# Perceiver block: rows of ones loaded by DMA, negated maxima split on GpSimd, no filler products at the seven group boundaries

### What does this kernel compute?

```python
x = x + _L0_xattn_ref(_layernorm(x), ctx_1024, ctx_1024, Wq, bq, Wk, bk, Wv, bv, Wo, bo, mask)
...
def _L0_xattn_ref(query, key, value, Wq, bq, Wk, bk, Wv, bv, Wo, bo, mask):
    H, D = (16, 8)
    q = (query @ Wq.T + bq).reshape(Bt, St, H, D).transpose(0, 2, 1, 3)
    k = (key @ Wk.T + bk).reshape(Bt, -1, H, D).transpose(0, 2, 1, 3)
    v = (value @ Wv.T + bv).reshape(Bt, -1, H, D).transpose(0, 2, 1, 3)
    scores = jnp.einsum('bhqd,bhkd->bhqk', q, k) / math.sqrt(D)
    scores = jnp.where(mask, scores, neg_inf)
    attention = jax.nn.softmax(scores, axis=-1)
    out = jnp.einsum('bhqk,bhkd->bhqd', attention, v)
    return out.transpose(0, 2, 1, 3).reshape(Bt, St, E) @ Wo.T + bo
```

### Which lines change?

The rows of ones become an input in DRAM, and two DMAs put them on rows 32 to 34 and 96 to 98 of K6, right behind the loads at the start; the two memsets go, and with them the wait of the 96 transfers for them. TensorE waits for the two DMAs before its first `scores`. VectorE only reduces the negated maxima; GpSimd makes the four steps of the split, with a wait after each, between its rescaling of the context (first two groups) or after it. The filler products of the seven boundaries go; the one set at unit 1 stays. The load of bpj and the store count on semaphores that exist already.

```diff
--- before.py
+++ after.py
@@ -355,7 +355,7 @@
 
 
         L = {n: sem("ld_" + n) for n in
-             ("x", "w0", "ctx0", "ctx1", "ctx2", "ctx3", "c32", "c16", "mq", "mt", "ms", "m1", "rows", "w1", "wl", "bpj", "wout", "wbig")}
+             ("x", "w0", "ctx0", "ctx1", "ctx2", "ctx3", "c32", "c16", "mq", "mt", "ms", "m1", "rows", "w1", "wl", "wout", "wbig", "ones")}
         dve_step = sem("dve_step")
         ln_var = sem("ln_var")
         ln_rstd = sem("ln_rstd")
@@ -474,11 +474,13 @@
             sp.dma_start(u8t, A["mask_t"]).then_inc(L["mt"], 16)
             sp.dma_start(rows[:, :], A["rows"].partition_broadcast(P).rearrange("p a n -> p (a n)"))\
                 .then_inc(L["rows"], 16)
+            for j in range(2):
+                r = 64 * j + MAX_ROWS
+                sp.dma_start(K6[r:r + 3].rearrange("p h b k -> p (h b k)").bitcast(F32), A["ones"][3 * j:3 * j + 3])\
+                    .then_inc(L["ones"], 16)
 
             sp.wait_ge(st("k_split"), 8)
             for hp in range(PAIRS0):
-                if hp in (0, 2):
-                    sp.wait_ge(st("ones"), 2 + hp // 2)
                 for i, (kp, _) in enumerate(TERMS):
                     for j in range(2):
                         r = 64 * j + TERM_ROWS[i]
@@ -491,21 +493,21 @@
             sp.wait_ge(st("cscale"), 8)
             sp.dma_start(w1[:, :], A["w1"]).then_inc(L["w1"], 16)
             sp.dma_start(wl[:, :], A["wl"]).then_inc(L["wl"], 16)
-            sp.dma_start(bpj[:, :], A["bpj"]).then_inc(L["bpj"], 16)
+            sp.dma_start(bpj[:, :], A["bpj"]).then_inc(L["wl"], 16)
 
             reached(sp, "kv_dead")
             n_out = o2["outT"][1]
             sp.dma_start(wbig[:, 0:n_out], A["w2"][:, 0:n_out]).then_inc(L["wout"], 16)
             sp.dma_start(wbig[:, n_out:n2], A["w2"][:, n_out:n2]).then_inc(L["wbig"], 16)
             reached(sp, "x_final")
-            sp.dma_start(out.rearrange("b t d -> t b d"), x[:, :, :]).then_inc(st("stored"), 16)
-            sp.wait_ge(st("stored"), 16)
+            sp.dma_start(out.rearrange("b t d -> t b d"), x[:, :, :]).then_inc(L["x"], 16)
+            sp.wait_ge(L["x"], 32)
 
 
         @block.gpsimd
         def _(pool):
 
-            one_pair = float(np.array([0x3F803F80], np.uint32).view(np.float32)[0])
+
             pool.memset(halves[:, :], -0.5).then_inc(st("halves"), 1)
             pool.memset(eps_col, LN_EPS).then_inc(st("eps"), 1)
             pool.wait_ge(st("halves"), 1)
@@ -515,16 +517,7 @@
                 pool.tensor_tensor(rstd[:, :], ve[:, :], halves[:, 0:2], ALU.pow).then_inc(ln_rstd, 1)
 
             pool.memset(V9[:, :, :, :, 8:9].rearrange("p b c h d -> p (b c h) d"), 1.0).then_inc(st("ones"), 1)
-            pool.wait_ge(st("ones"), 1)
-
-            pool.memset(K6[:, 0:2].rearrange("p h b k -> p (h b k)").bitcast(F32), one_pair).then_inc(st("ones"), 1)
-            pool.wait_ge(st("ones"), 2)
             ln(0)
-            pool.wait_ge(ln_rstd, 1)
-            pool.memset(K6[:, 2:PAIRS0].rearrange("p h b k -> p (h b k)").bitcast(F32), one_pair)\
-                .then_inc(st("ones"), 1)
-
-            pool.wait_ge(st("ones"), 3)
             pool.wait_ge(L["mq"], 16)
             pool.tensor_scalar(maskq[:, :], u8q, -1.0, BIG, ALU.add, ALU.mult).then_inc(mark("maskq"), 1)
             reached(pool, "maskq")
@@ -547,13 +540,34 @@
                 pool.dma_start(MTs[64 * j:64 * j + 64].rearrange("p c q -> p (c q)"),
                                MT[64 - 64 * j:128 - 64 * j].rearrange("p c q -> p (c q)")).then_inc(L["ms"], 16)
 
+            part = [tiny16[:, :].rearrange("p (h k) -> p h k", h=4)[:, :, i] for i in range(3)]
+
+            def split_maxima(n):
+
+                pool.wait_ge(st("nm_max"), n + 1)
+                if n:
+                    pool.wait_ge(st("nm_psum"), n)
+                pool.tensor_copy(part[0], nm0[:, :]).then_inc(st("nm_split"), 1)
+                pool.wait_ge(st("nm_split"), 4 * n + 1)
+                pool.tensor_tensor(nr0[:, :], nm0[:, :], part[0], ALU.subtract).then_inc(st("nm_split"), 1)
+                pool.wait_ge(st("nm_split"), 4 * n + 2)
+                pool.tensor_copy(part[1], nr0[:, :]).then_inc(st("nm_split"), 1)
+                pool.wait_ge(st("nm_split"), 4 * n + 3)
+                pool.tensor_tensor(part[2], nr0[:, :], part[1], ALU.subtract).then_inc(st("nm_split"), 1)
+                pool.wait_ge(st("nm_split"), 4 * n + 4)
+
+            split_maxima(0)
             for n in range(8):
+                if n == 4:
+                    split_maxima(1)
                 s = slice(n * 512, (n + 1) * 512)
                 pool.wait_ge(st("crs"), n + 1)
                 pool.tensor_tensor(ctxT[:, s], ctxT[:, s], cvar[:, n, :], ALU.mult).then_inc(st("cscale"), 1)
                 pool.wait_ge(st("cscale"), n + 1)
                 pool.tensor_scalar(ctxT[:, s], ctxT[:, s], W0("lnxw"), W0("lnxb"), ALU.mult, ALU.add)\
                     .then_inc(st("cn_ready"), 1)
+            for n in range(2, GROUPS):
+                split_maxima(n)
             ln(1)
 
             pool.wait_ge(st("pv_done"), ITEMS)
@@ -986,7 +1000,7 @@
             for n in range(4, 6):
                 context_mean(n)
             pe.wait_ge(st("cen_0"), 4)
-            pe.wait_ge(st("ones"), 3)
+            pe.wait_ge(L["ones"], 32)
 
             def scores(w):
 
@@ -1006,7 +1020,7 @@
                 mm.then_inc(st("s1_ready"), 1)
 
             def neg_max(n):
-                pe.wait_ge(st("nm_split"), n + 1)
+                pe.wait_ge(st("nm_split"), 4 * n + 4)
                 if n == 0:
                     reached(pe, "pv_clear")
                 elif n >= 2:
@@ -1021,10 +1035,8 @@
 
                 n, cc = t // GUNITS, t % GUNITS
                 g, b = n // 2, n % 2
-                if t == 1 or t and cc == 0:
-                    if t > 1:
-                        pe.wait_ge(st("exp0"), 2 * t - 1)
-                    keep_busy(P2_BANKS[2 * t % 3], 4)
+                if t == 1:
+                    keep_busy(P2_BANKS[2], 4)
                 if cc == 0:
                     pe.wait_ge(st("nm_rows"), 2 * n + 2)
                 if t >= 1:
@@ -1134,7 +1146,7 @@
             pe.matmul(PS[:, 3, 0:256], W1("gq"), xT[:, :], start=True, stop=True)
             pe.matmul(PS[:, 3, 256:512], W1("gk"), xT[:, :], start=True, stop=True).then_inc(mark("qk_psum"), 1)
             pe.wait_ge(st("g1_ready"), 1)
-            pe.wait_ge(L["wl"], 16)
+            pe.wait_ge(L["wl"], 32)
             for b in range(B):
                 mm = pe.matmul(PS[:, b, :], g1[0:DK, 0, b * P:(b + 1) * P], wl[:, 0:SLOTS], start=True, stop=True)
             mm.then_inc(mark("f_psum"), 1)
@@ -1534,7 +1546,6 @@
                 if e + 2 <= E1:
                     up(e + 2)
                 if e == 2:
-                    pe.wait_ge(L["bpj"], 16)
                     reached(pe, "gateT_ready")
                     for b in range(B):
                         mm = pe.matmul(PS[:, 5, b * P:(b + 1) * P], gateT[0:E1, b * P:(b + 1) * P], bpj[:, :],
@@ -1657,14 +1668,8 @@
                     return
                 v.wait_ge(st("s1_used"), CHUNKS * (n + 1))
                 if n:
-                    v.wait_ge(st("nm_psum"), n)
-                step(v.tensor_reduce(nm0[:, :], mx0[:, n % 2], AX.X, ALU.max, negate=True))
-                part = [tiny16[:, :].rearrange("p (h k) -> p h k", h=4)[:, :, i] for i in range(3)]
-                step(v.tensor_copy(part[0], nm0[:, :]))
-                step(v.tensor_tensor(nr0[:, :], nm0[:, :], part[0], ALU.subtract))
-                step(v.tensor_copy(part[1], nr0[:, :]))
-                v.tensor_tensor(part[2], nr0[:, :], part[1], ALU.subtract).then_inc(st("nm_split"), 1)
-                v.wait_ge(st("nm_split"), n + 1)
+                    v.wait_ge(st("nm_split"), 4 * n)
+                v.tensor_reduce(nm0[:, :], mx0[:, n % 2], AX.X, ALU.max, negate=True).then_inc(st("nm_max"), 1)
 
             def sums_out(n):
 
@@ -2153,6 +2158,7 @@
                               a["L1_ffn_Wfc"].transpose(1, 0, 2).reshape(P, -1),
                               ktile(a["L1_ffn_Wproj"].reshape(-1, D))], 1),
         "c32": c32, "c16": c16,
+        "ones": np.full((6, PAIRS0 * B * KEYS // 2), 0x3F803F80, np.uint32).view(np.float32),
     }
     nc = _bacc.Bacc("TRN2", target_bir_lowering=False, num_devices=1)
     arrays = {f"in_{k}_dram": np.ascontiguousarray(v) for k, v in arrays.items()}
```

### Where does the old version spend its time?

The page is one execution under the profiler, slowest core; times in us unless marked ns, Lnnn a source line. Parts: engine busy times, 40 slices in busy tenths (PEclk is TensorE's granted clock), DMA queues, the critical chain, the costliest instruction groups (busy, mean ns, idle before and its releaser), DMA issues. The chain is left out here.

```text
span 607.3 us, 11584 instructions
## 1 busy us (share of the span) xinstructions
PE 529.2 (87%) x4570; PEld 322.3 (53%) x4570; DVE 377.4 (62%) x921; ACT 316.7 (52%) x614; POOL 142.4 (23%) x99
## 2 busy tenths in 40 slices
PE   3598878888889799988989878999996999968897
PEld 0362334444445367858555534667553556625697
DVE  4875768787832757886576776553766654484411
ACT  1474757676773733352176555443783745155443
POOL 7630460000000112237255540000773000020000
PEclk9699979898999999998799989999999999999899
DMA  8044444500000000000000000000000000250000
GB/s 323 26 71 110 99 98 105 216 3 2 3 2 2 1 1 1 1 0 2 1 1 0 1 1 1 1 1 3 1 0 1 2 1 2 86 243 1 2 1 9
DMA packets 4357, 21.59 MB, mean 36 GB/s; under 512 B 1080, under 2 KB 1600, under 8 KB 3280
## 3 DMA queue, kind: packets, MB, share of 16 engines
q1 hardware_dynamic: 4144, 20.34, 11.0%
q0 software_dynamic: 160, 0.52, 0.5%
HBM read 13.91 MB, written 0.13 MB: 23 GB/s over the span
## 5 line engine op out<-in xcount | busy, mean ns | idle before, releaser
L1653 DVE CUSTOM_DVE_ANT_0 mask<-PS,maskq 128x512 bf16<-128x512 f32 x128 | 82.7, 688 | 32.0 <-PE PS L1003 28.4
L693 ACT ACTIVATE mask<-PS 128x512 f32<-128x512 f32 x128 | 74.3, 596 | 30.1 <-PE PS L1045 24.6
L583 POOL TENSOR_TENSOR tiny<-tiny,halves 128x8 f32<-128x8 f32 x34 | 55.7, 1638 | 94.1 <-DVE tiny L1819 94.0
L515 POOL TENSOR_TENSOR tiny<-tiny,halves 128x2 f32<-128x2 f32 x10 | 7.3, 728 | 210.3 <-DVE tiny L1568 210.3
L1942 DVE CUSTOM_DVE_ANT_0 R<-PS,mask 128x512 f32<-128x512 f32 (+1 forms) x60 | 33.8, 608 | 30.2 <-PE PS L1325 30.0
L921 PE MATMUL PS<-c 128*128 128x512 bf16 x170 | 42.8, 393 | 10.2 <-ACT mask L693 7.0
L1325 PE MATMUL PS<-R 64*128 64x512 f32 (+1 forms) x160 | 41.2, 603 | 3.8 <-DVE tiny L1942 3.6
L1061 PE MATMUL PS<-mask,R 128*9 128x128 f32 x1024 | 41.9, 279 | 0.0
L765 ACT ACTIVATE R<-PS 128x512 f32<-128x512 f32 x34 | 20.3, 597 | 38.0 <-PE PS L1242 36.3
L1352 PE MATMUL PS<-R 128*64 128x128 f32 x544 | 38.5, 280 | 0.1
L1352 PEld LDWEIGHTS PS<-R 128*64 128x64 f32 x544 | 28.9, 136 | 17.3 <-ACT R L817 7.9
(11 more groups left out here) (332 smaller groups left out, 1048.2 us busy)
## 6 DMA issues: line engine op xcount, KB each, us to landing
R<-R SPq DMA_DIRECT2D x96, 64.0 KB
R<-in_w_dram SPq DMA_DIRECT2D x1, 4608.0 KB, 13.9
w<-in_w_dram SPq DMA_DIRECT2D x1, 2989.5 KB, 12.1
w_ctx<-in_ctxT_dram SPq DMA_DIRECT2D x4, 512.0 KB, 7.7
rows<-in_rows_dram SPq DMA_DIRECT2D x1, 996.0 KB, 12.3
c<-in_c_dram SPq DMA_DIRECT2D x1, 656.5 KB, 10.2
w<-in_c_dram SPq DMA_DIRECT2D x1, 576.0 KB, 10.9
R<-R POOLq DMA_DIRECT2D x2, 256.0 KB, 6.3
```

Of the source, the lines that this page charges most:

```text
L583: pool.tensor_tensor(rnk1[:, n % 2, :], ssk1[:, n % 2, :], halves[:, 0:8], ALU.pow).then_inc(st("krn"), 1)
L693: act.activation(PT0[:, i % 3, :], PS[:, P2_BANKS[i % 3], :], ACT.Exp).then_inc(st("exp0"), 1)
L1653: v.tensor_tensor_reduce(junk[:, i % 2, :], PS[:, P1_BANKS[i % 3], :], maskq[:, c * 512:(c + 1) * 512], 1.0, LOWEST, ALU.add, ALU.max, mx0 ...
```

### How long did it take before?

| what | us |
|---|---|
| time, median of 3 | 605.02 |
| profiled execution: its time / its span | 609.07 / 607.3 |
| busy: PE, DVE, ACT, POOL | 529.2, 377.4, 316.7, 142.4 |
| loads, span 0 to 20 us | 269 and 261 GB/s in the two halves, 0 after |
| granted TensorE clock, 10 to 20 and 20 to 30 us | 0.64, 0.68 |
| granted TensorE clock in stretches of 14 us, 62 to 174 us | 1.00, 0.76, 1.00, 0.90, 0.98, 0.99, 0.88, 1.00 |
| unit to unit inside a group (starts of `scores_T` products at 93.14 ... 96.02 us) | 1.44 |
| GpSimd, small ones: pow on 128x2, memset on 128x1 | 0.70, 0.10 |

### Faster or slower?

Faster: a run takes 3.7% less time than it did.

The changed kernel takes 583.78 us (median of 4 runs, 580.84 to 585.93) beside 605.28 for the kernel before (median of 4): ratio 0.9634, 95% interval 0.9599 to 0.9669, a gain of 21.5 us (20 to 24 by the interval). The profiled execution took 580.84 us, span 578.8; that of before 609.07, so the two spans lie 28.5 us apart, 7 us more than the medians.

A forecast was written before the change was run, and what follows sets the result against it. VectorE, stalled by the memset, sets the pace at the start; at boundaries a serial chain with fillers on the path. 9.5 + 6.8 + 3 = 19.3 us, 605.0 to 585.7 us; expected 586, range 578 to 595.

The forecast's parts named there:

- The first step: At the start: GpSimd's large memset (10.03 to 20.37 us) holds VectorE's normalisation, 10.51 us, and everything behind it.
- The term for the start: At the start: without the memset VectorE goes on near 10.4 us, gaining 9.5 us of the 10.1.
- The term for the fillers: At seven boundaries: the fillers after the exponential are all on the path, 7 x 0.97 = 6.8 us.
- The term for the split: At seven boundaries: split on GpSimd brings the turn 0.3 to 0.6 us sooner, 7 x 0.4 = 3 us.
- The strongest way to a slower end: Through most groups: without fillers the clock could stay low, about 45 us over 60 units, giving 625 us; slower: 0.04.

### Why was the prediction right, and which terms were mis-sized?

The prediction gave 586 us, 578 to 595, faster; measured 583.8 instead of 605.3, 21.5 us less. Three causes of like size make that gain. By the traces the start without the stall is worth 9.1 us, the split of the maxima on GpSimd 8.1 and the absent fillers 6.2; timed alone they gained 6.3, 9.5 and 9.5 us, each uncertain by 2 to 3.

The first step, that a large GpSimd memset of the rows of ones held VectorE's first normalisation for 10 us and all behind it, was right: with only the memset started after the normalisation, and nothing else touched, the kernel took 597.0 us instead of 605.9. In the trace the two `tensor_scalar` took 0.60 us instead of 10.51. Which instructions are held was not in the prediction: beside that memset the `scalar_tensor_tensor` out of PSUM and the `tensor_tensor` of the key split ran at their usual 0.75 and 0.68 us, while beside GpSimd's mask conversion, which reads SBUF, one such `tensor_tensor` took 1.52 us (12.88 us in the changed kernel's trace). The Trainium skill, "SBUF — State Buffer", section "Who interferes with whom", has this split: `tensor_scalar` can take the port pair that VectorE shares with GpSimd and then one fully blocks the other, while a VectorE instruction with two SBUF inputs contends only with a GpSimd instruction that reads SBUF. The traces agree with each: the `tensor_scalar` held for 10.51 us, and the `tensor_tensor` at 0.68 us beside the memset, which only writes, and at 1.52 beside the conversion, which reads.

The term for the start, 9.5 us, is nearly right where the clock stays up behind the first product, and too high where it falls. The traces give 9.9 us of stall less 0.5 up to the first transfer and 0.4 from there to the first reduction, some 9.1 with what rounding leaves; the other 2.2 us by which the first reduction came earlier are a load that landed at 8.14 us in the one execution and at 5.98 in the other. What the sum left out is a fall of the clock. The transfers into K6 start 10 us earlier, but TensorE then waits 3.1 us for them instead of 1.2. With the ones loaded by DMA and nothing else changed, the clock went to its lower level behind that wait (products of 512 columns took 0.61 us instead of 0.39), and it took 14.26 us instead of 11.29 from the first product to the first reduction, 3.0 more. That kernel gained 6.3 us in all. Such a fall is not peculiar to the early start: five of the eight kernels traced have one among the first products, four of the five with the early start and one of the three with the late one.

The term for the fillers, 7 x 0.97 = 6.8 us, was nearly right: with them alone taken away the period between two reductions fell from 14.50 to 13.62 us. Put back into the changed kernel they cost 0.88 us at each of the seven boundaries, 6.2 us in the traces and 6.4 by the medians. They were last on the path and nothing waited behind them.

The term for the split, 7 x 0.4 = 3 us, was mis-sized, and this is the step that missed: moved alone it gained 9.5 us. At an ordinary boundary it is worth 0.74 us. GpSimd's four steps take 1.02 us beside VectorE's 0.8, but the `scores` product and the turn of the maxima behind it (`neg_max`) no longer wait for VectorE: from the reduction to ScalarE's copy it went from 2.42 to 1.69 us. At the last boundary, where no `scores` are left, it loses 0.3 (from reduction to copy 1.69 us, and 1.40 before). The larger part was not in the sum at all: at the first boundary VectorE's steps stood beside GpSimd's rescaling of the context, which both reads and writes SBUF, and took 1.03, 0.65 and 1.19 us where they else take 0.17 to 0.18; TensorE waited 2.66 us, and in the trace of before it went on at the lower clock. The period between the two reductions around it was 18.71 us and is 13.13 now, 5.6 us less, of which 1.6 are the ordinary gain of split and fillers. The prediction had read a boundary at 96 us, where GpSimd is idle, and multiplied it by seven. Of the seven only the five between the first and the last are alike, and even there 0.74 is above the 0.3 to 0.6 us that it allowed.

The strongest way to a slower end, that the clock would stay low without fillers, did not come. With the fillers alone away, the granted clock was 1.00 from 90 to 180 us, and its mean over the whole execution was 0.968 to 0.982 in four executions beside 0.963 to 0.974 in seven of the kernel before. In the changed kernel it was 1.00 from the second reduction to the eighth. The three falls in the trace of before (0.66, 0.83 and 0.83 in stretches of 10 us) were at boundaries that had their fillers. Each of the two inner ones cost 1.5 us. In the four traces with the split on VectorE a fall came at the first boundary each time, behind a pause of 2.7 us, and in three of them at one or two later boundaries too; in the four with the split on GpSimd at no boundary. One trace of each kernel does not settle why some ordinary boundaries had a fall and others not. The Trainium skill, "TensorE: Matmul & The Clock Gate", section "HAM oscillation — how this bites in real kernels", tells of a kernel in which TensorE waits for a transfer between stretches of work, drops to the lower clock in each wait and pays for it in every stretch; the falls behind the waits of 2.7 us at the first boundary agree, though it is VectorE that is awaited there, and of the ordinary boundaries, with waits of 0.6 and 1.1 us, only some have a fall (two in the trace of before).

Together: 9.1 for the start, 6.2 for the fillers, 0.74 x 6 - 0.3 = 4.1 for the split and 4.0 for the first boundary make 23.4 us; with a fall of the clock behind the first product 20.4; measured 21.5. Not in this sum are the falls at later boundaries, 1.5 us each: two in the trace of before, one in each of the two others with fillers and the split on VectorE. How often each fall comes in an execution is not known, so the sum is no closer than some 3 us. The changed kernel's traced execution, without a fall behind the first product, was the fastest of its four (580.8 us, the others 583.2 to 585.9), which fits a fall there as the usual case, but does not show it. The three parts alone gained 6.3 + 9.5 + 9.5 = 25.3 us, more than the whole, which fits that the two at the boundaries both take away the same falls of the clock (argued, not measured apart), and each ratio is uncertain by 0.3 to 0.5%, 2 to 3 us. That the total came out within 2.2 us of the forecast is in part luck: a split priced 5 us too low met a start priced at its best.

### What carries over to other kernels?

Look for GpSimd and VectorE instructions that end together: VectorE's then shows a duration several times its usual one and not a wait. Before taking such a GpSimd instruction away, move it: one wait that put the memset behind the normalisation gained 8.8 us, and the kernel with that and the other two parts of the change was at least as fast as the one that loads the ones (579.3 us beside 583.8). A cost read at one of several like boundaries should be compared with the first, where other engines may be busy with other work, and a filler that stands behind the pause it is meant for should be tried away: it costs its whole length and here kept nothing up.

### What was not expected of the hardware?

- Even instructions on 128 x 4 elements are held: a cast took 1.03 us beside a GpSimd `tensor_tensor` of 1.27, and 0.18 with GpSimd idle.
- The same memset of 10.34 us holds one VectorE instruction for its whole length and others not at all: the `tensor_scalar` of 128 x 128 from SBUF to SBUF stood, the larger `scalar_tensor_tensor` and `tensor_tensor` of 128 x 512 ran at 0.75 and 0.68 us. So it is not told by their size.
- Pauses of TensorE of 2.7 to 3.2 us were followed by the lower clock in six of the seven places where the traces have them (the first boundary in the four kernels with the split on VectorE, the first product in two of the three with ones loaded by DMA); the seventh, the changed kernel's own trace, had a wait of 3.07 us and no fall. Shorter waits for a transfer among the first products were followed by a fall in three traces (1.56, 1.81 and 2.28 us) and by none in two (1.41 and 1.38 us). So in these traces the length of one pause alone does not tell whether a fall follows.
